# Order of gate, counts and turns around the switch from attention to experts

## The diff under test

Six edits. The scratch of the block list (`bm`, `bv`) lies at other columns of the same buffer. ScalarE does the second block's GELU ahead of the store of the first block's result. VectorE makes the first tile's places behind the second choice, ahead of `finish(3)`. On TensorE, `outputs(7)` waits for one turned gate tile instead of two, `turn_gate(1)` stands behind it and waits for all attention outputs to be taken, and `gate_logits(1)` stands between the two halves of `out_project(3)`. `gate_logits(3)` stands ahead of `counts(2)`. The third block's rows are turned ahead of the eighth instead of the fifth slice of the first block's output.

```diff
--- before.py
+++ after.py
@@ -208,7 +208,7 @@
         wsel3 = att_f[:, 0:NT * ROWS3].rearrange("p (t e) -> p t e", t=NT)
         spread_rows = (attT[:, :, :], att[:, :].rearrange("p (t n) -> p t n", t=NT))
         slots_c = A2[:, 4096:4096 + 2 * (NT - 1) * E].rearrange("p (c t e) -> p c t e", c=2, t=NT - 1)
-        bm, bv = (A2[:, at:at + OVER * E * MORE].rearrange("p (o i) -> p o i", o=OVER) for at in (4096, 4608))
+        bm, bv = (A2[:, at:at + OVER * E * MORE].rearrange("p (o i) -> p o i", o=OVER) for at in (6144, 6656))
         cnt = c2q[:, 3 * P:3 * P + NT * 2 * E].rearrange("p (t e) -> p t e", t=NT)
         blk_f = sb("blk_f", [P, 2, MAX_BLOCKS]); blk_i = sb("blk_i", [P, 2, MAX_BLOCKS], I32)
         steps = sb("steps", [P, 4])
@@ -779,8 +779,8 @@
             split_hi(0, w1_in[0], 16, range(2))
             split_hi(1, next_in[1], 16, range(2))
             act.wait_ge(scattered, 16 * 2 * NT)
+            gelu(1, 1, 16, True)
             store_first(0, 0)
-            gelu(1, 1, 16, True)
             for count, n in ((gelu_half, 2), (h_high, 2), (w2_high, 2 * CH)):
                 act.sem_inc(count, n)
             split_hi(1, w1_in[1], 16, range(2, KT))
@@ -1447,11 +1447,11 @@
             choose(1)
             norm_by_root(2)
             after_choice(1)
+            place(0)
             finish(3)
             variance(3)
             take_counts(1)
             norm_by_root(3)
-            place(0)
             take_logits(2)
             choose(2)
             after_choice(2)
@@ -1825,7 +1825,7 @@
                 n, u = m % NT, m % 2
                 pe.wait_ge(pT_ready, 2 * m + 2)
                 if m >= 2 * NT - 2:
-                    pe.wait_ge(cT_ready, m + 3)
+                    pe.wait_ge(cT_ready, 2 * NT + 1)
                 if m:
                     pe.wait_ge(o_ready, 2 * m)
                     pe.wait_ge(o_low, 4 * min(m, NT))
@@ -1864,7 +1864,7 @@
                 pe.wait_ge(normed, 2 * NT + n + 1)
                 if n:
                     pe.wait_ge(cT_ready, 2 * NT + n)
-                pe.wait_ge(o_ready, 2 * (NT + min(n + 2, NT)))
+                pe.wait_ge(o_ready, 2 * (NT + min(2 * n + 2, NT)))
                 transposes(TB, cn[:, n, :]).then_inc(cT_psum, 1)
 
             def gate_logits(n):
@@ -1969,11 +1969,11 @@
             out_project(2, 0)
             out_project(2, 1)
             values(7)
-            turn_gate(1)
             counts(0)
             outputs(7)
+            turn_gate(1)
+            out_project(3, 0)
             gate_logits(1)
-            out_project(3, 0)
             out_project(3, 1)
             turn_gate(2)
             counts(1)
@@ -1981,8 +1981,8 @@
             gate_logits(2)
             turn_gate(3)
             dispatch(0, 1)
+            gate_logits(3)
             counts(2)
-            gate_logits(3)
             dispatch(1, 0)
             dispatch(1, 1)
             counts(3)
@@ -2033,7 +2033,7 @@
                     pe.wait_ge(y_taken, b + 1)
                 if isinstance(b, int):
                     for f in range(FT):
-                        if between and f == FT // 2:
+                        if between and f == FT - 1:
                             between()
                         ins = mm(YP[:, :], hT[:, u, f, :], w2[:, u, f * D:(f + 1) * D],
                                  start=(f == 0), stop=(f == FT - 1))
```

## The program it belongs to

```python
out = ctx2.reshape(b, s, d) @ out_w.T + out_b        # second causal attention, 16 heads of 32
x = x + out
h = layernorm(x)
logits = h @ gate_w.T                                # 14 experts
probs = softmax(logits); top2_p, top2_i = top_k(probs, 2)
w = top2_p / max(top2_p.sum(-1), 1e-10)
hh = gelu(einsum('nd,edf->nef', h, w1) + b1)         # 512 -> 1024, exact gelu
all_out = einsum('nef,efd->ned', hh, w2) + b2        # 1024 -> 512
moe = w[:, 0:1] * all_out[n, top2_i[:, 0]] + w[:, 1:2] * all_out[n, top2_i[:, 1]]
result = x + clip(h + moe, -100, 100)
```

## The kernel as it stood

| what | us |
|---|---|
| time, median of 3 runs (lowest to highest) | 432.95 (432.45 to 433.37) |
| the profiled execution, own time | 431.55 |
| the profiled execution, span | 429.9 |
| busy: TensorE | 409.6 (95%) |
| busy: VectorE | 332.9 (77%) |
| busy: ScalarE | 212.9 (50%) |
| busy: GpSimd | 60.3 (14%) |
| last outputs of the attention, on TensorE | 215.22 to 216.0 |
| VectorE takes them (two instructions) | 216.25 to 217.0 |

### One profiled run, no edit

The page is one execution under the profiler, slowest core; times in us unless marked ns, Lnnn a source line. Parts: engine busy times, 40 slices in busy tenths (PEclk is TensorE's granted clock), DMA queues, the critical chain, the costliest instruction groups (busy, mean ns, idle before and its releaser), DMA issues.

```text
span 429.9 us, 8272 instructions
## 1 busy us (share of the span) xinstructions
PE 409.6 (95%) x3090; PEld 312.9 (73%) x3090; DVE 332.9 (77%) x618; ACT 212.9 (50%) x369; POOL 60.3 (14%) x80
## 2 busy tenths in 40 slices
PE   1999999999999999999999989999999999999995
PEld 1566565688898899995568745788777778777783
DVE  4758788866259883448977999898998899899666
ACT  4345325130556343131536233796877888778510
POOL 2130000000422120112103701000000000000162
PEclk9999999999999999999999999999999999999998
DMA  7999799999960460009324659889999999995662
GB/s 254 392 379 369 237 401 375 353 408 408 409 236 23 103 247 2 2 3 367 124 93 159 235 208 381 297 324 369 383 387 350 375 382 360 392 368 198 222 193 98
DMA packets 50734, 116.74 MB, mean 272 GB/s; under 512 B 3286, under 2 KB 3302, under 8 KB 50704
## 3 DMA queue, kind: packets, MB, share of 16 engines
q1 hardware_dynamic: 38176, 92.28, 58.3%
q10 hardware_dynamic: 10448, 19.15, 11.6%
q0 software_dynamic: 2080, 4.90, 3.5%
HBM read 94.04 MB, written 21.23 MB: 268 GB/s over the span
## 4 chain that ended last, share of the span: by engine, by line
PE 67%; DMA 13%; DVE 9%; POOL 3%; ACT 3%; issue 3%; SPq 1%; ACTq 0%; DVEq 0%; POOLq 0%
PE banks L2015 4%; PE banks L2013 4%; PE banks L2014 4%; PE banks L2046 4%; DMA w<-in_wlT 3%; PE banks L1734 3%; PE banks L2057 3%; PE banks L2056 3%; PE banks L1623 3%; PE banks L2055 3%; DMA A<-in_ctxT 3%; PE banks L1744 3%; PE banks L1739 3%; PE banks L1624 3%; PE banks L1858 3%
## 5 line engine op out<-in xcount | busy, mean ns | idle before, releaser
L1374 DVE TENSOR_TENSOR w_lo<-w,w_hi 128x1024 fp32r<-128x1024 f32 x48 | 55.5, 1218 | 0.0
L662 ACT ACTIVATE w_hi<-w 128x1024 fp32r<-128x1024 f32 x48 | 47.4, 1094 | 2.1 <-DMA w<-in_w 2.1
L747 ACT ACTIVATE A<-banks,b_sb 128x128 f32<-128x128 f32 x112 | 30.4, 382 | 24.3 <-PE banks L2026 9.3
L2013 PE MATMUL banks<-w_hi,cT_r 128*128 128x512 f32 x100 | 40.1, 401 | 0.0
L2015 PE MATMUL banks<-w_hi,cT_r 128*128 128x512 f32 x100 | 39.0, 390 | 0.0
L2014 PE MATMUL banks<-w_lo,cT_r 128*128 128x512 f32 x100 | 39.0, 390 | 0.0
L858 POOL TENSOR_TENSOR A<-A,hrec 128x1024 f32<-128x1024 f32 x8 | 16.4, 2048 | 66.6 <-DVE hrec L1192 66.6
L900 POOL DMA_DIRECT2D b_sb<-in_b1T x12 | 6.5, 542 | 137.1 <-ACT A L747 121.8
L1623 PE MATMUL banks<-w_lo,A2r 128*128 128x512 f32 x52 | 22.7, 437 | 1.6 <-ACT A2r L529 1.3
L1183 DVE TENSOR_REDUCE hmax<-banks 128x16 f32<-128x1024 f32 x8 | 9.8, 1221 | 18.2 <-PE banks L1809 18.2
L2015 PEld LDWEIGHTS banks<-w_hi,cT_r 128*128 128x128 f32 x100 | 18.8, 188 | 4.0
(11 more groups left out here) (353 smaller groups left out, 1045.0 us busy)
## 6 DMA issues: line engine op xcount, KB each, us to landing
w<-in_w SPq DMA_DIRECT2D x24, 2048.0 KB, 10.3
rows_dram<-A ACTq DMA_DIRECT2D x1, 14592.0 KB, 45.6
A<-in_ctxT SPq DMA_DIRECT2D x8, 1024.0 KB, 11.0
A<-in_ctx SPq DMA_DIRECT2D x8, 1024.0 KB, 9.5
w<-in_w SPq DMA_DIRECT2D x5, 1024.0 KB, 7.6
w<-in_wlT SPq DMA_DIRECT2D x3, 1024.0 KB, 15.0
wqkv<-in_wqkvT SPq DMA_DIRECT2D x1, 3072.0 KB, 16.2
w<-in_convT SPq DMA_DIRECT2D x1, 3072.0 KB, 18.1
```

Of the source, the lines that this page charges most:

```text
L662: nc.scalar.activation(w1_hi[:, u, k * F:(k + 1) * F], w1[:, u, k * F:(k + 1) * F], ACT.Copy).then_inc(hi_ready, 1)
L747: ins = nc.scalar.activation(hT[:, u, f, :], HT[f // 4][:, tile(f % 4)], ACT.Gelu, bias=b1_sb[:, u, f:f + 1])
L1374: nc.vector.tensor_tensor(w1_lo[:, u, part], w1[:, u, part], w1_hi[:, u, part].bitcast(F32), ALU.subtract).then_inc(lo_ready, 1)
L2013: mm(HP[u][c][:, :], xr[:, 0, u, k, :], high[:, at], start=(i == 0), stop=False)
```

## Timing with the edit

New time over old: 1.0077, so slower.

| | before | after |
|---|---|---|
| median, us (lowest to highest, 14 executions each, side by side) | 432.55 (430.99 to 433.62) | 436.28 (433.28 to 437.24) |
| ratio after to before | | 1.0077, 95% interval 1.0057 to 1.0097 |
| the profiled execution, own time | 431.55 | 436.31 |
| its span | 429.9 | 434.7 |
| its mean granted TensorE clock | 0.997 | 0.992 |

By the ratio the change makes the kernel 0.77% slower, 3.3 us; the two medians lie 3.7 us apart.

What follows compares the result with a forecast made beforehand. The prediction took TensorE, busy 95% of the span, to bound the tail; with VectorE's chain about 2 us late and TensorE's gain handed back, 432.95 + 1.9 gave 434.8 us, range 433.6 to 435.7.

Steps and rivals of the forecast that it cites:

- The order costs the routing 1.6 us: Gate stage: second tile's logits 3 us later, net delay about 1.2 us, counts about 0.4; dispatch, scatter and TensorE move 1.6.
- swapping the counts behind the fourth logits: Gate stage: counts placed behind the fourth logits were to add about 0.4 us to the routing's delay.
- The late turn of the third block hides the 2.03 us gather wait, and VectorE's chain hands it back: First output: three more 0.87 us slices hide the gather wait; VectorE's chain, about 2 us late, returns the gain at its release.
- The early GELU gives nothing: Second block's GELU, freed from the store: saves a 0.30 us wait that VectorE's same chain covers.
- Behind it TensorE runs without stalls, so the delay lasts: 432.95 + 1.9: After VectorE's release of TensorE: no stalls follow, so the delay stays to the end, giving 434.8 us.
- The start of the sum, 432.95: The time in us to which the prediction added the 1.9 us delay to reach 434.8 us.
- The rival way: VectorE's chain has slack, TensorE keeps 2.03 and 0.30 us against 1.6 lost: 432.2 us; chances 0.15 within 0.2%, 0.07 faster.

## Looking back

### Why the prediction had the direction and missed the size

The main cause of the loss is the new order around the second gate tile: TensorE does the last attention outputs first, then waits for VectorE to take them, then does half a projection, and only then the tile's logits. That order alone made the kernel 0.74% slower (435.39 against 431.72 us, 4 executions), as much as the whole change (0.77%). The late turn of the third block alone cost 0.33% (433.23 us), and the two do not add up. With only the order put back the changed kernel was still 0.46% slower than the kernel before (434.39 us); with both put back the loss was gone (431.86 us, ratio 0.9986, interval 0.9966 to 1.0006).

The loss has two parts. One is waiting: executions of the changed kernel in which TensorE's clock hardly fell (mean 0.998 or more) took 433.28 to 433.88 us, against a median of 431.60 for the kernel before at 0.997 or more, about 2 us more (the two come from different series, so this is good to some tenths). The other is the rest, 1.3 us of the ratio's 3.3: TensorE's clock, which in the pauses that the waiting makes falls to 1.2 GHz more often than it did. The new order alone shows both: in its one trace the last dispatch came 1.3 us later by waiting, and the clock took 1.55 us at the projection and 1.57 us in the first output's later slices (5.17 us instead of 3.60).

- The order costs the routing 1.6 us. Right in mechanism, a little low. The last dispatch (the matmuls that make the second block) starts 3.25 us later, measured from a common mark ahead of the change. Of that 1.4 us is clock: from the gate tile's turn to its logits there are 3.60 us in the changed kernel and 2.19 us where TensorE had been kept busy just before. The waiting is the other 1.85 us. With TensorE kept busy, and so the clock up, the logits came 3.0 us later, as forecast. VectorE did idle, 4.74 us in the profiled execution, and did make the first tile's places ahead of the last tile's finish (224.18); swapping the counts behind the fourth logits cost a wait of 0.54 us where 0.4 was estimated.
- The late turn of the third block hides the 2.03 us gather wait, and VectorE's chain hands it back. Right in mechanism. With the late turn alone the release (the turn of the expert weights, which stands behind VectorE's rows of the fourth block) came 0.34 us later, not 2 us earlier. In the full change VectorE took the turned block 3.59 us later than before, and the release came 3.59 us later; between them there are 17.67 us of VectorE's work both times. One reading was a little off: in the kernel before TensorE's own turns ended at 270.13 us and VectorE's rows at 270.01, so neither held the other up, and the chain became what TensorE waits for only with the change. The forecast said about 2 us: without the 1.4 us of clock it is 2.2.
- The early GELU gives nothing. Right: with the late turn but the GELU behind the store TensorE waited 2.83 us for it, with the early GELU it waited 2.67 us at the release instead. The place of the wait changed.
- "Behind it TensorE runs without stalls, so the delay lasts: 432.95 + 1.9." This step failed. TensorE did run without stalls, but at half its clock for some microseconds. The sum priced every wait at its length, 1.9 us where 2.2 were measured, and put nothing for the clock behind it. In the profiled execution it fell twice, behind 1.14 and 1.39 us of pause in the gate stage (1.4 us lost) and behind 2.67 us at the release (1.6 us lost): 3.0 us, against 2.2 us of waiting at the release (3.59 less the 1.4 of clock in it). Filling only the pause at the release with useless turns brought the median down from 436.28 to 434.31 us and the ratio to the kernel before from 1.0077 to 1.0037 (on another chip, where the kernel before had a median of 433.10).
- The start of the sum, 432.95, was itself a mixture: the kernel before took 431.6 us where its clock stayed up, and 432.3 to 433.8 in the executions with a mean clock of 0.994 or less. The profile that the rows were taken from shows a clock of 0.997, and so one that hardly fell; its own time was 431.55.
- The rival way, that TensorE keeps its gain and the time is 432.2 us, did not happen.

The Trainium skill's page "TensorE: Matmul & The Clock Gate", section "Part 1: The HAM clock gate", says that the clock has two levels, 1.2 and 2.4 GHz, set by how busy the engine has been recently, and that the hardware's judging does not start with the kernel, so that the point of change varies from run to run. The traces agree with the two levels, 0.43 against 0.22 us between the same products, and are in keeping with the rest: a pause of 2.0 to 2.1 us ahead of the first output's later slices was followed by the low clock in one trace (5.17 us for four slices) and not in two others (3.60 us). Filling a pause did not always help: with the gate stage's pauses and the one at the release filled, the clock fell 10 us later than in the changed kernel, behind an idle 1.27 us, and the median was 436.01 us (4 executions).

What stays open: in which share of executions each place is hit. There is one trace of each kernel, and the mean clock of the other executions does not say where it fell. Nor does that mean order the times closely: six executions of the kernel before at 0.996 took 431.46 to 434.19 us, so something beside it may move them, or a mean hides it. Two kernels were not run: the late outputs with the gate tile's logits directly behind its turn, and the changed kernel with only the late turn put back, which would show what the order costs it by itself.

### What to carry to other kernels

Find what releases TensorE last, and start there: a wait of TensorE that another engine's chain outlasts gives nothing when it is hidden, and moving its work ahead of that engine's input makes the chain start later. An engine that feeds a serial chain of small operations (here logits to choice to places) must get its input first; with half a projection put in front, 1.88 us with the clock up, and a wait ahead of the turn, its logits came 3.0 us later. And a pause of TensorE, here of 1.14 to 2.67 us, had two prices, its length and, in part of the executions, about 1.5 us of low clock behind it: compare executions by their mean clock before a difference under 1% is put down to anything.

### What the runs showed of the hardware

- The granted clock was low behind these pauses: 1.14 and 1.39 us with 0.86 us of matmuls between them, 2.67 us alone, and 0.21 and 0.81 us in one trace (projection 5.37 instead of 3.67 us), though not in three others with the same two pauses.
- The low stretch behind the release reached from about 273.8 to 277.2 us, with TensorE busy all through it, and cost 1.6 us.
- Turns of the identity, with results that nobody reads, held the clock up in the stretch right behind them (22 of them in 2.57 us, then a granted clock of 1.00).
